# An engine loop over two steps for TensorE's scan, with state parts in two buffers

## The edit

TensorE's 62 steps become 31 rounds of a loop whose body holds two steps. The instructions of a round are the same each time, so the three parts of a column now lie in `now`, two buffers used in turn, and `state` keeps one number per element. The loop's waits are on constants: a semaphore is raised to 1 by VectorE and taken back to 0 by the matmul that passed it (`banks_read`, `parts_ready`). ScalarE copies each new column out of `now`, to `state` on the way right and, scaled, to `out_sb` on the way left, in place of GpSimd's scaling; its later passes are spread over the first steps. `UNITS` takes one unit of bank 2 ahead of bank 3's bias.

```diff
-    UNITS = ((0, None), (1, None), (2, None), (3, None), (2, 0), (3, 0), (1, 0), (0, 0), (0, 1), (4, None), (1, 1),
+    UNITS = ((0, None), (1, None), (2, None), (2, 0), (3, None), (3, 0), (1, 0), (0, 0), (0, 1), (4, None), (1, 1),
...
-        state = sb("state", [P, COLS, CT, PARTS, ROWS])
+        state = sb("state", [P, COLS, CT, ROWS])
+        now = sb("now", [P, 2, CT, PARTS, ROWS])
...
+            for i in range(COLS - 2, STEPS - 1):
+
+                w = scan_column(i)
+                pool.wait_ge(carried, i + 2)
...
+            act.wait_ge(first_ready, 1)
+            act.activation(out_sb[:, 0, :, :], now[:, 0, :, 0, :], ACT.Copy, scale=state_scale[:, 0:1]).then_inc(carried, 1)
+            for i in range(STEPS - 1):
+                w = scan_column(i)
+                act.wait_ge(new_ready, (i + 1) * len(GROUPS))
+                fresh = now[:, (i + 1) % 2, :, 0, :]
+                if i < COLS - 2:
+                    act.activation(state[:, w, :, :], fresh, ACT.Copy).then_inc(carried, 1)
+                else:
+                    act.activation(out_sb[:, w, :, :], fresh, ACT.Copy, scale=state_scale[:, 0:1]).then_inc(carried, 1)
+                if i < NORM_STEPS:
+                    for ct in range(i * CT // NORM_STEPS, (i + 1) * CT // NORM_STEPS):
+                        normed(NORM_PASSES[1], ct)
+                elif i < NORM_STEPS + CT:
+                    if i == NORM_STEPS:
+                        act.wait_ge(norm_ready, POOL_NORMS)
+                        act.wait_ge(late_norm_ready, CT * len(NORM_PASSES))
+                    gated_skip(i - NORM_STEPS)
...
+            def unit_products(b, q, j, last_j, taken):
                 for o in range(BANKS[q].start, BANKS[q].stop):
                     lanes = slice(o * P, (o + 1) * P)
                     for k in range(GROUPS[j].start, GROUPS[j].stop):
-                        parts = upper[:, w, k, :, :, 1].rearrange("p s r -> p (s r)")
+                        parts = upper[:, b, k, :, :, 1].rearrange("p s r -> p (s r)")
                         ends = (j, o, k) == (last_j, BANKS[q].stop - 1, GROUPS[j].stop - 1)
-                        pe.matmul(out_tile(q, o), w_hi[:, k, lanes], parts, start=False, stop=False)
+                        first = pe.matmul(out_tile(q, o), w_hi[:, k, lanes], parts, start=False, stop=False)
+                        if taken is not None:
+                            first.then_inc(taken, -1)
+                            taken = None
                         last = pe.matmul(out_tile(q, o), w_lo[:, k, lanes], parts, start=False, stop=ends)
                 return last
 
 
             ends_with = {q: [j for p, j in UNITS if p == q][-1] for q in range(len(BANKS))}
             pe.wait_ge(bias_split, 3 * PARTS)
-            for i in range(STEPS):
-                waited = set()
-                for q, j in UNITS:
-                    if j is None:
-                        if i > 0:
-
-                            pe.wait_ge(y_ready, (i - 1) * len(BANKS) + q + 1)
-                        else:
-
-                            pe.wait_ge(affine_ready, 1)
-                        bias_products(q)
-                        continue
-                    if j not in waited:
-
-                        pe.wait_ge(state_ready, i * len(GROUPS) + j + 1)
+            pe.wait_ge(w_lo_done, CT)
+            pe.wait_ge(affine_ready, 1)
+            with nc.Fori(0, STEPS // 2, engines=[mybir.EngineType.PE]):
+                for b in range(2):
+                    waited = set()
+                    for q, j in UNITS:
+                        if j is None:
+                            if q == 0:
+                                pe.wait_ge(banks_read[b], 1)
+                            product = bias_products(q)
+                            if q == 0:
+                                product.then_inc(banks_read[b], -1)
+                            continue
+                        if j not in waited:
+
+                            pe.wait_ge(parts_ready[j], 1)
+                        last = unit_products(b, q, j, ends_with[q], None if j in waited else parts_ready[j])
                         waited.add(j)
-                    if i == 0:
-                        pe.wait_ge(w_lo_done, GROUPS[j].stop)
-                    last = unit_products(i, q, j, ends_with[q])
-                    if j == ends_with[q]:
-                        last.then_inc(bank_done, 1)
+                        if j == ends_with[q]:
+                            last.then_inc(bank_done, 1)
...
+            def rest(b, tiles, part):
+
+                return dve.tensor_tensor(now[:, b, tiles, part + 1, :], now[:, b, tiles, part, :],
+                                         upper[:, b, tiles, part, :, 1], ALU.subtract)
...
+            dve.tensor_tensor(now[:, 0, :, 0, :], now[:, 0, :, 0, :], over_rows(g_shift), ALU.add).then_inc(first_ready, 1)
+            dve.wait_ge(first_ready, 1)
             link(rest(0, every, 0))
-            rest(0, every, 1).then_inc(state_ready, len(GROUPS))
+            dve.sem_inc(banks_read[0], 1)
+            for j in range(len(GROUPS)):
+                rest(0, GROUPS[j], 1).then_inc(parts_ready[j], 1)
...
             def summed(i, q):
 
                 dve.wait_ge(bank_done, i * len(BANKS) + q + 1)
-                dve.tensor_reduce(y[:, BANKS[q], :], by_slot(q).rearrange("p c s r -> p c r s"), AX.X, ALU.add)\
-                    .then_inc(y_ready, 1)
+                total = dve.tensor_reduce(y[:, BANKS[q], :], by_slot(q).rearrange("p c s r -> p c r s"), AX.X, ALU.add)
+                if q in LAST_BANK:
+                    total.then_inc(y_ready, 1)
+                elif q == 2:
+                    total.then_inc(banks_read[(i + 1) % 2], 1)
 
             def rectified(i, q):
 
-                dve.wait_ge(y_ready, i * len(BANKS) + LAST_BANK[q] + 1)
+                dve.wait_ge(y_ready, i * len(LAST_BANK) + q + 1)
...
+                if q == 0 and i > 0:
+
+                    dve.wait_ge(carried, i)
+                if w == 0:
+                    dve.scalar_tensor_tensor(out_sb[:, w, tiles, :], bent[:, tiles, :], side[:, 0:1], out_sb[:, w, tiles, :],
+                                             ALU.mult, ALU.add).then_inc(new_ready, 1)
+                else:
+                    dve.scalar_tensor_tensor(now[:, (i + 1) % 2, tiles, 0, :], bent[:, tiles, :], w_unit[:, 0:1],
+                                             state[:, w, tiles, :], ALU.mult, ALU.add).then_inc(new_ready, 1)
 
             def second_part(i, q):
                 if scan_column(i) > 0:
                     dve.wait_ge(new_ready, i * len(GROUPS) + q + 1)
-                    rest(scan_column(i), GROUPS[q], 0).then_inc(rest_ready, 1)
+                    rest((i + 1) % 2, GROUPS[q], 0).then_inc(rest_ready, 1)
 
             def third_part(i, q):
                 if scan_column(i) > 0:
                     dve.wait_ge(rest_ready, i * len(GROUPS) + q + 1)
-                    rest(scan_column(i), GROUPS[q], 1).then_inc(state_ready, 1)
+                    rest((i + 1) % 2, GROUPS[q], 1).then_inc(parts_ready[q], 1)
```

More of the change, by code:

```diff
@@ L246, in gated_norm_and_column_scan_kernel @@
         rest_ready = sem("rest_ready")
-        state_ready = sem("state_ready")
-        first_unscaled = sem("first_unscaled")
+        parts_ready = [sem(f"parts_ready{j}") for j in range(len(GROUPS))]
+        banks_read = [sem(f"banks_read{b}") for b in range(2)]
+        first_ready = sem("first_ready")
+        carried = sem("carried")
         first_gated = sem("first_gated")
-        out_unscaled = sem("out_unscaled")
         out_ready = sem("out_ready")
@@ L260, in gated_norm_and_column_scan_kernel @@
         NORM_PASSES = ((3, 8), (8, COLS))
+        NORM_STEPS = 4
         BIAS_LANES = tuple(32 * part for part in range(PARTS))
@@ L283, in gated_norm_and_column_scan_kernel @@
         act_signs = signs_sb[:, :]
-        upper = state[:, :, :, :, :].rearrange("p w c s r -> p (w c s r)").bitcast(bf16)\
-            .rearrange("p (w c s r two) -> p w c s r two", w=COLS, c=CT, s=PARTS, two=2)
+        upper = now[:, :, :, :, :].rearrange("p b c s r -> p (b c s r)").bitcast(bf16)\
+            .rearrange("p (b c s r two) -> p b c s r two", b=2, c=CT, s=PARTS, two=2)
         def scan_column(i):
@@ L473, in _ @@
             for w in range(1, POOL_NORMS + 1):
-                pool.tensor_tensor(state[:, w, :, 0, :], x_sb[:, :, w, :], over_rows(g_scale), ALU.mult)\
+                pool.tensor_tensor(state[:, w, :, :], x_sb[:, :, w, :], over_rows(g_scale), ALU.mult)\
                     .then_inc(norm_scaled, 1)
                 pool.wait_ge(norm_scaled, w)
-                pool.tensor_tensor(state[:, w, :, 0, :], state[:, w, :, 0, :], over_rows(g_shift), ALU.add)\
+                pool.tensor_tensor(state[:, w, :, :], state[:, w, :, :], over_rows(g_shift), ALU.add)\
                     .then_inc(norm_ready, 1)
-            def unscaled(w, done):
```

(50 more changed lines are left out.)

## What the kernel has to compute

```python
def gated(x, w, bn_w, bn_b):                 # three such layers
    u = stack([mean(x), max(x), std(x)])     # per channel, over the plane
    z = ((u - median(u)) ** 3 * w).sum(-1) / sqrt(1 + 1e-5) * bn_w + bn_b
    return x * sigmoid(z)
x = x + gated(group_norm(x), ...)            # x: (4, 1024, 32, 32)
f = group_norm(x)
def step(prev, x_i):                         # one column: 1024 channels
    y = Wc @ prev + conv_b                   # Wc: 1024 x 1024
    return where(y >= 0, y, a * y) + x_i
f = scan(step, columns 0..31, left to right)
f = scan(step, columns 31..0, right to left)
out = x + f
```

## Baseline

| what | value |
|---|---|
| time, median of three runs | 331.15 us (328.92 to 332.6) |
| profiled execution, its own time | 332.34 us |
| its span on the slowest core | 330.4 us (all cores: 321.4 to 330.4) |
| TensorE matmul busy | 282.1 us (85%) |
| VectorE busy | 246.8 us (75%) |
| ScalarE busy | 64.1 us (19%), none of it in the scan after its first slices |
| GpSimd busy | 67.8 us (21%) |
| TensorE on the chain that ended last | 73%; issue 8%; VectorE 10% |

### One profiled run, no edit

How to read it: one execution, slowest core, us unless ns; L and a number is a source line. 1 busy time by engine, 2 the same in 40 slices (tenths; PEclk the granted TensorE clock), 3 DMA queues, 4 the chain that set the end, 5 groups by cost and what they waited for, 6 DMA issues and landing times.

```text
span 330.4 us, 18938 instructions; the slowest of 8 cores (321.4 to 330.4 us)
## 1 busy us (share of the span) xinstructions
PE 282.1 (85%) x8558; PEld 249.7 (76%) x8558; DVE 246.8 (75%) x1330; ACT 64.1 (19%) x155; POOL 67.8 (21%) x150
## 2 busy tenths in 40 slices
PE   5559884875899988888888889998999899999886
PEld 5444341432599988888888889998999899999885
DVE  2565688688787877777777778787788778877776
ACT  5555848484591000000000000000000000000000
POOL 7451326227401000000000000122222222222121
PEclk9996999799899999999999999999999999999999
DMA  7998000000000000000000000001001010101011
GB/s 185 264 292 282 6 1 2 0 1 0 2 5 6 4 5 4 4 5 4 4 6 5 4 4 5 6 4 37 22 19 35 5 36 6 37 4 38 4 37 34
DMA packets 5312, 11.76 MB, mean 36 GB/s; under 512 B 1112, under 2 KB 1264, under 8 KB 5232
## 3 DMA queue, kind: packets, MB, share of 16 engines
q1 hardware_dynamic: 5232, 10.56, 10.5%
HBM read 8.46 MB, written 2.10 MB: 32 GB/s over the span
## 4 chain that ended last, share of the span: by engine, by line
PE 73%; DVE 10%; issue 8%; SPq 3%; DMA 3%; ACT 2%; POOL 0%; DVEq 0%; POOLq 0%; ACTq 0%
PE ps_out L721 32%; PE ps_out L720 31%; PE ps_out L618 4%; PE ps_out L710 4%; DMA other_sb<-x_other 3%; SPq L308 2%; ACT signs_sb L563 1%; SPq L309 1%; DVE cube L1053 1%; PE ps_values L664 1%; DVE spread L1045 1%; DVE rstd L770 1%; DVE cube L1072 1%; DVE below_flags L1011 1%; PE ps_out L634 1%
## 5 line engine op out<-in xcount | busy, mean ns | idle before, releaser
L720 PE MATMUL ps_out<-state,w_hi 128*128 128x48 bf16 x3968 | 218.4, 183 | 10.5 <-issue 9.4
L721 PE MATMUL ps_out<-state,w_lo 128*128 128x48 bf16 x3968 | 217.6, 183 | 8.2 <-issue 7.9
L721 PEld LDWEIGHTS ps_out<-state,w_lo 128*128 128x128 f16 x3968 | 207.5, 96 | 12.0 <-issue 11.3
L720 PEld LDWEIGHTS ps_out<-state,w_hi 128*128 128x128 f16 x3968 | 207.3, 95 | 12.1 <-issue 9.7
L1104 DVE TENSOR_REDUCE y<-ps_out 128x16 f32<-128x48 f32 x310 | 72.3, 235 | 49.4 <-PE ps_out L721 48.1
L1091 DVE TENSOR_TENSOR state<-state 128x32 f32<-128x32 f32 (+1 forms) x368 | 73.0, 198 | 4.3
L482 POOL TENSOR_SCALAR out_sb<-state,state_scale 128x128 f32<-128x128 f32 x32 | 12.0, 376 | 208.8 <-DVE state L1091 197.1
L1110 DVE SCALAR_TENSOR_TENSOR bent<-y,slope 128x48 f32<-128x48 f32 x186 | 49.0, 264 | 2.3
L1127 DVE SCALAR_TENSOR_TENSOR state<-bent,w_unit,state 128x48 f32<-128x48 f32 x183 | 48.1, 263 | 0.0
L618 PE MATMUL ps_out<-ones_bf 128*128 128x512 bf16 x136 | 38.4, 423 | 0.0
L710 PE MATMUL ps_out<-bias_places,bias_parts 128*128 128x48 bf16 x310 | 31.2, 195 | 0.8 <-DVE y L1104 0.6
(11 more groups left out here) (199 smaller groups left out, 186.3 us busy)
## 6 DMA issues: line engine op xcount, KB each, us to landing
w_raw<-w_t SPq DMA_DIRECT2D x8, 512.0 KB, 13.5
x_sb<-x_own SPq DMA_DIRECT2D x8, 256.0 KB, 7.3
other_sb<-x_other SPq DMA_DIRECT2D x8, 256.0 KB, 7.9
out_cols<-out_sb SPq DMA_DIRECT2D x7, 256.0 KB, 2.3
out_cols<-out_sb SPq DMA_DIRECT2D x1, 192.0 KB, 1.9
params<-gates SPq DMA_DIRECT2D x1, 60.0 KB, 6.1
bias_rows<-conv_bias SPq DMA_DIRECT2D x3, 4.0 KB
out_cols<-out_sb SPq DMA_DIRECT2D x1, 48.0 KB, 1.5
```

The source lines that it names most:

```text
L720: pe.matmul(out_tile(q, o), w_hi[:, k, lanes], parts, start=False, stop=False)
L721: last = pe.matmul(out_tile(q, o), w_lo[:, k, lanes], parts, start=False, stop=ends)
```

## A guess before measuring

TensorE was taken to set the pace through the scan: 331 us, minus 17 us of instruction loading, plus 2 us for 31 back edges, gives 316 us, range 308 to 334; chance of over 1% faster 0.68.

## Timing with the edit

The kernel now needs 6.0% less time.

The changed kernel takes 311.15 us, the median of four runs (309.24 to 312.2), against 330.54 us before, now also the median of four (328.92 to 332.6): a ratio of 0.940, with a 95% interval of 0.933 to 0.948. The profiled execution took 309.24 us, with a span of 307.5 us on its slowest core.

The account below looks back on a forecast made before the run.

Parts of the forecast that it names:

- the regular holes of TensorE: Idle times ahead of TensorE's unit products in the scan, 0.55 us each, one step apart, read as instruction loading.
- the 17.3 us: Idle time of TensorE's unit products ending on "issue", 9.4 + 7.9 us; up to all of it was to go.
- The forecast's step "without a hole" of 3.58 us: A later scan step before the change, 233.79 - 230.21 us, set against 4.00 us for a step with a hole.
- The step that took all other work to be off TensorE's path: In the scan, ScalarE's copies, VectorE's additions, GpSimd's saved operation and later biases were taken as off the path, without a price.
- What the forecast named as off the path: ScalarE's copy per step, VectorE's additions waiting on a copy two steps old, GpSimd's one operation less per output column.
- The back edges: 31 jumps back of TensorE's loop, new on the path: 0 to 9 us in all, taken as 2 us.
- The rival: Two-step body not kept; 31 back edges wait 1.04 us each for a packet: 32 us more, 363 us; slower 0.24.

## Looking back

### Why the prediction was right, and where its terms were not

The forecast was 316 us, between 308 and 334, and faster; the kernel took 311.15 us, down from 330.54.

**The main cause: TensorE's instructions are no longer loaded during the scan.** The forecast read the regular holes of TensorE as the loading of its written-out program and expected that a body of two steps would stay loaded. So it did: the instruction queue's packets fell from 66 to 4, the idle time ahead of the unit products from 18.7 to 0.1 us, and nearly every step takes 3.53 us where before steps took up to 4.84. With the loop written out again and nothing else changed the kernel took 342.56 us with 67 packets. Written out with semaphores that count up, which takes away the price of the loop's own waits, it took 332.46 us with 66 packets: without the loop nothing of the gain is left. That it is the staying loaded and not the loop shows with longer bodies: 6 steps in the body gave 46 packets and 357.38 us, 10 steps gave 80 packets and 377.55 us.

**What the loading cost was undersized.** The forecast took the 17.3 us that the profile puts down to "issue" ahead of the unit products. The shortest steps of the kernel before take 3.42 us, so 61 of them need 208.6 us of the 236.05 us that the scan took on the slowest core: 27.4 us went to holes there, and 22.5 us on the core that lost least. The rows show less because a matmul's record lasts 183 ns, while products without a hole start about 26 ns apart; idle time counts only from the end of the record. From start to start, that core has 61 gaps of 0.17 to 0.75 us in the scan; beyond 26 ns they add up to 28.0 us, beyond 183 ns to 18.5. The forecast's step "without a hole" of 3.58 us holds such a gap of 0.20 us, of which only 0.02 lie behind the end of a record:

```profile
231.07 0.18 PE L720 MATMUL ps_out<-state,w_hi 128*128 128x48 bf16 x1
231.27 0.18 PE L721 MATMUL ps_out<-state,w_lo 128*128 128x48 bf16 x1
```

**The step that took all other work to be off TensorE's path failed.** After the change a step with nothing loaded takes 3.53 us, not 3.42. The forecast gave no price to the new order of the units, nor to the take-backs, by which matmuls of TensorE lower the semaphores again that they waited for. In written-out steps without a hole the new order took 3.47 us and the old one 3.42, so 0.05 us are the order's. The remaining 0.06 came with the take-backs, and the place is the step's first unit product: it starts 57 ns after VectorE's part ends in steps without a hole where the waits count up, and 146 ns after it in every step of the changed kernel, where each wait whose matmul takes the semaphore back is an instruction of its own (a record of 51 ns). Over 61 steps 0.11 us are 6.7 us, and 27.4 - 6.7 = 20.7 us less fits the 20.4 us between the two slowest cores; this splits the measured gain and doesn't test it. What the forecast named as off the path was so: with the two buffers, fewer waits and ScalarE's copies, but written out, counting up and in the old order, the kernel took 330.7 us. GpSimd's and ScalarE's work decided nothing.

**The back edges were taken at 2 us in all and lengthen no step.** 31 rounds jump back 30 times, not 31. Each jump opens 0.04 us between two products, but TensorE then waits that much less for VectorE's part, and both steps of a round last 3.53 us.

**The rival's condition did not come about, and its price was far too low.** It said that a body which isn't kept waits for a packet at each back edge, 1.04 us by the queue's share. The body of two steps was kept. With longer bodies, which were not, the missed back edges made their step 6.9 to 7.7 us longer than 3.53 us on the slowest core of each run, and the granted clock fell behind the idle time (from 2.4 GHz to means of 0.80 and 0.71 of it in two windows there, in part at 1.2 GHz). If the two-step body weren't kept, 30 such misses would be an estimated 207 us (30 x 6.9), not 32. The Trainium skill, Runtime: NRT & Kernel Launch, "Instruction fetch mechanics", names 128 KiB or 2,048 instructions for TensorE and, beside it, a window of two pages out of which a taken branch forces a fetch. The runs speak against the two pages here: the body of two steps has 540 instructions with its separate waits, more than two packets of 259, and after 4 packets in all nothing was loaded. With the 2,048 they agree at two steps and at ten (about 2,700 instructions, each back edge a miss); at six (about 1,600) every second back edge missed, although that is below 2,048, and there the measurement decides.

**That the time came so near the forecast is in part luck, as misjudged terms lean against each other:** 10 us more of loading and 2 us of back edges that weren't there on one side, 7 us of new work in the step on the other. With the loading sized right and the rest still at nothing, the same sum would have given 306 us, below the range.

### What to carry to other kernels

When an engine's idle time returns at a fixed count of its own instructions and ends on "issue", compare the instruction queue's packets with the engine's instructions. Here a loop whose body stays loaded removed both, and the same loop with too long a body (357.38 and 377.55 us) was worse than none (342.56 us). Take the step without a stall from the shortest steps of the trace, not from one that merely shows no idle row, and look at the distance from start to start where records overlap. A wait on a matmul that also takes its semaphore back became an instruction of its own on the engine that loops: here 10.1 us in the written-out scan, and 0.06 us per step in the loop.

### What the runs showed of the hardware that was not expected

- A taken back edge to a body that is loaded opened 0.04 us between two products and lengthened no step of 3.53 us, as TensorE waits for VectorE just behind it. One to a body that isn't loaded added 6.9 to 7.7 us to its step on the slowest cores, of which some 4.2 to 4.7 us are one idle stretch, against the about 1 us that a packet takes in the queue.
- A body of about 6 packets was loaded in one round, kept in the next, and loaded again in the third: every second back edge missed. Why it isn't kept longer stays open.
- Four waits with take-backs per step added 0.06 us to a step with nothing to load, and 10.1 us over 62 steps where the program is loaded on the way: holes of 22.4 us in all against 13.8. What makes the loading dearer beside them was not tried further.
- Raising a semaphore by 2 gave VectorE an instruction of its own for each raise (245 more, 21 ns each by their records); raising it by 1 did not.
